# An attention and expert layer on one core: eight rounds in place of nine in the search for each expert's first tokens, without its small copies

## The chip, the core and the metric

The kernel runs on one core of a Trainium2 chip. The core has five engines that run side by side and wait for each other by semaphores: TensorE (PE in the profile; PEld is its weight load), VectorE (DVE), ScalarE (ACT), GpSimd (POOL) and SyncE (SP, which here only issues DMAs). The metric is the device time of one execution in microseconds. Three runs of the kernel before gave 555.17, 556.66 and 553.41 us; the median is 555.17 us.

## The reference

The input h has 4 sequences of 512 tokens of 256 numbers, 2048 tokens in all. It is normalised, and two branches of it are added to it: attention with 16 heads over compressed queries, keys and values, and a layer of 64 experts. Every token picks 8 experts, and every expert takes only the first 64 tokens that picked it, in the order of the tokens:

```python
xn = _layernorm(x)
q = rms_norm(h @ w_q_a, g_q_a) @ w_q_b          # 16 heads, 128 + 64 rotated
kv_nope, k_pe = split(h @ w_kv_a)               # 64 + 64 rotated
out = softmax(causal(q k^T * scale)) v @ w_o
topk_w, topk_idx = top_k(softmax(xf @ router_w.T), 8)
pos = (cumsum(onehot, axis=0) * onehot).sum(-1) - 1
valid = pos < CAP                               # CAP = 64: an expert's first 64 tokens
hmid = silu(xb @ w_gate) * (xb @ w_up);  yb = hmid @ w_down
x = x + attention + scatter(yb * topk_w)
```

What the change touches is the way to `pos < CAP`: for each of 64 experts the list of its first 64 tokens.

## The kernel before

The program has four stages. In the first (to about 73 us of the span) the input is normalised, multiplied by the small weights, and the heads' weights are combined. The second, the query stage (about 73 to 188 us), makes the rotated and transposed queries of all tokens and heads. The third (to 508 us) is attention, with two experts' work woven in per turn. The fourth adds everything up and writes it out.

The query stage is a loop of 64 steps, written out by hand on each engine (the functions `queries`). A step handles four heads of 128 tokens:

- PE: five products into PSUM (`project(i + 3)`, L1273), then four transposes (`q_t(i)`, L1280) of the rotated query. `project` runs three steps ahead; it waits until ACT has emptied its PSUM bank.
- DVE: `rotate(i + 3)` (L996) multiplies the freshly projected half by the sines; `q_low(i - 1)` (L1004) takes the low half of the transposed query out of PSUM. Between the two stands whatever else the step has been given.
- ACT: `four_heads(i + 2)` (L692) copies the projection out of PSUM, `q_high(i)` (L697) takes the high half of the transposed query.
- POOL: `rope(i)`, two instructions (L526 and L528), waits for `four_heads(i)`; PE's `q_t(i)` waits for it. Single steps of POOL also carry parts of the last keys (`key_rope`, `key_low`, L467 to L477).

The search for the first tokens lies in DVE's steps. `KEYT` holds on each of 128 partitions (64 experts, and for each expert two halves of the tokens) 1024 numbers: a number that falls with the token's place where the token chose the expert, and zero elsewhere. One round (`first_of_halves`) finds the eight largest of each partition (L1014, `dve.max` into `EIGHT`), replaces them by zero in `KEYT` (L1016, `match_replace`, in the trace a MATCH_VALUE_LOAD and a MATCH_REPLACE8) and copies them to their columns of the table `KM` (L1017). Ahead of each of the two operations stands a copy of one number into `small` (L1012), which carries the wait for the operation before. `TOP_STEPS` says at which of the 64 steps each half of a round stands. In the steps 48 to 55 `first_of_all` joins the two halves: one copy (L1022), then eight rounds on 64 partitions (L1024, L1027) into `K64`. SP writes `K64` to DRAM and reads it back in another layout as `KX`; at step 59 DVE waits for it (`row_numbers`, L1032).

Other pieces in DVE's steps: the low halves of the last compressed queries (`qa_low`, L918, steps 15, 18, 24 and 27) and the experts' shares (`expert_shares`, L978 to L985, steps 18 to 21). After `qa_low` of step 27 SP issues, one after the other, a transpose of those queries (L371), two transposes of keys (L361) and the write of the shares to `token_rows` (L381). At step 32 ACT waits for the landing of all of these before `q_high` (L743 to L746), since from there on the queries overwrite the places that these are read from; at step 48 it waits in the same way for the last round of the search (L749).

Of the kernel before, what the change touches and what calls it, by code (L numbers as in the profile page):

```python
# [8 lines left out]
F32 = mybir.dt.float32  # L9
# [5 lines left out]
P = 128  # L15
# [42 lines left out]

HORDER = sorted(range(NH), key=lambda hd: (pair_of(hd), hd))
PAIRS = E // 2  # L60
ROUNDS = 9


QORDER = (1, 2, 0, 3)
# [2 lines left out]
HEADS_BEFORE = [0, 0, 1, 2, 3, 4, 5, 6, 8, 9, 10, 11, 12, 13, 15, NH, NH]  # L67


TOP_STEPS = [9, 11, 13, 14, 16, 17, 23, 25, 26, 28, 29, 31, 33, 36, 39, 41, 44, 47]  # L70


def heads_at(j):
# [29 lines left out]
def mla_moe_kernel(nc, h, w_q_a, g_q_a, w_q_b, w_kv_a, g_kv_a, w_kv_b, w_o, router_w, w_gate, w_up,  # L103
# [7 lines left out]
    with ExitStack() as ctx:  # L111
# [19 lines left out]


        KM = sb("first_of_halves", [P, 8 * ROUNDS + CAP], F32)
        EIGHT = sb("eight_keys", [P, 8], F32)
        K64 = sb("first_of_all", [E, CAP], F32)
        KX = sb("first_by_slot", [P, PAIRS], F32)
        ROWNO = sb("slot_rows", [P, PAIRS], F32)
# [436 lines left out]
        def _(act):  # L574
# [140 lines left out]
            def queries():  # L715
                for i in range(4 * NB):
                    b, m = place(i)
                    if i == 6:
                        keys_by_expert()
                    if i + 2 < 4 * NB:  # L720
                        four_heads(i + 2, (i + 2) % 16)
                    if i == 1:
                        scale_root(3)
                    if i == 10:
                        keys_high(2)
                    if 2 <= i < 18:
                        shares_exp(i - 2)
                    if i in (13, 16, 19, 21):
                        qa_high((13, 16, 19, 21).index(i) + 12)
                    if 22 <= i < 30:  # L730
                        shares_out(2 * i - 44)
                        shares_out(2 * i - 43)
                    if i == 24:
                        keys_high(3)
                    if i == 4 * NB - 1:

                        act.wait_ge(s_proj, 4 * NB)
                        exps(0)
                    if m == 0 and b == 2:
                        act.wait_ge(s_qad[0], 80)  # L740
                        act.wait_ge(s_qad[1], 80)
                    if m == 0 and b == 0:
                        act.wait_ge(s_ktd, 128)  # L743
                        act.wait_ge(s_rowsd, 48)
                        for g in (2, 3):
                            act.wait_ge(s_qad[g], 80)  # L746
                    if m == 0 and b == 3:
                        act.wait_ge(s_moe0, 16)
                        act.wait_ge(s_tk, 3 * ROUNDS)  # L749
                    q_high(i, b, m)  # L750


# [66 lines left out]
        def _(dve):  # L819
# [188 lines left out]

            def first_of_halves(n, half):

                after(dve, s_tk, 3 * n + half)
                dve.tensor_copy(small[0:1, 48 + half:49 + half], cst[0:1, 0:1])  # L1012
                if half == 0:
                    dve.max(EIGHT[:, :], KEYT).then_inc(s_tk, 1)  # L1014
                else:
                    dve.match_replace(KEYT, EIGHT[:, :], KEYT, 0.0).then_inc(s_tk, 1)  # L1016
                    dve.tensor_copy(KM[:, n * 8:n * 8 + 8], EIGHT[:, :]).then_inc(s_tk, 1)  # L1017

            def first_of_all(n):
                if n == 0:  # L1020
                    dve.wait_ge(s_tk, 3 * ROUNDS)
                    dve.tensor_copy(KM[0:E, 8 * ROUNDS:], KM[E:P, 0:CAP]).then_inc(s_tk, 1)  # L1022
                dve.wait_ge(s_tk, 3 * ROUNDS + 1 + n)
                dve.max(K64[:, 8 * n:8 * n + 8], KM[0:E, :]).then_inc(s_first, 1)  # L1024
                if n < 7:
                    dve.wait_ge(s_first, n + 1)
                    dve.match_replace(KM[0:E, :], K64[:, 8 * n:8 * n + 8], KM[0:E, :], 0.0).then_inc(s_tk, 1)  # L1027
# [437 lines left out]
```

## Time and profile before

| what | value |
|---|---|
| median of three runs | 555.17 us |
| the profiled execution, its own time | 555.63 us |
| its span, first to last instruction | 553.8 us |
| PE busy over the span | 512.8 us (93%) |
| DVE busy | 418.1 us (75%) |
| ACT busy | 358.9 us (65%) |
| POOL busy | 331.4 us (60%) |
| granted TensorE clock | 1.00 throughout |

Busy shares are averages over four stages with different limits. The change lies in the query stage, so that stage has to be read by itself: which engine never stands still there, what releases the others, and what the idle time between them adds up to.

### The profile page before, as it was taken

The page shows a single profiled execution, that of the slowest core. Times are in us where ns is not written, and L with a number is a line of the kernel's source. Part 1 is how long each engine was busy: PE and PEld are TensorE (multiplying, and loading weights), DVE is VectorE, ACT ScalarE, POOL GpSimd, SP SyncE. Part 2 cuts the span into 40 slices and gives each one's busy share as a digit, 9 for nine tenths or more (in the row PEclk, how much of TensorE's full clock was granted, in tenths as well). Part 3 has the DMA queues.
Part 4 walks back from the last instruction along what each step waited for, and adds up shares of the span by engine and source line. Part 5 has one row for each costly group of instructions (what it writes and reads, how often), then busy time and mean ns, then how long its engine had stood idle before and what let it go on. Part 6 is the DMA issues. An engine that isn't in the chain of part 4 may idle for free.

```text
span 553.8 us, 12088 instructions
## 1 busy us (share of the span) xinstructions
PE 512.8 (93%) x4010; PEld 349.8 (63%) x4010; DVE 418.1 (75%) x1141; ACT 358.9 (65%) x1120; POOL 331.4 (60%) x480
## 2 busy tenths in 40 slices
PE   1999978988999698999999999999999999999997
PEld 1555535544565466677656677666776666777886
DVE  4488788999998787877878778788787888784031
ACT  2577677877767566877767777677776776874000
POOL 0112358988999535766556666555665555764195
PEclk9999999999999999999999999999999999999999
DMA  8997230023300403534334353333433434423772
GB/s 241 266 363 238 49 67 11 11 43 65 83 2 3 104 8 78 120 75 108 87 79 104 78 118 78 88 95 78 103 92 87 96 78 74 109 40 84 234 250 67
DMA packets 75963, 56.10 MB, mean 101 GB/s; under 512 B 28288, under 2 KB 74240, under 8 KB 75776
## 3 DMA queue, kind: packets, MB, share of 16 engines
q1 hardware_dynamic: 68752, 45.51, 29.7%
q0 software_dynamic: 6144, 9.44, 10.2%
q8 instruction: 33, 0.54, 0.4%
q10 hardware_dynamic: 1008, 0.39, 0.3%
q14 instruction: 26, 0.21, 0.1%
HBM read 38.82 MB, written 13.34 MB: 94 GB/s over the span
## 4 chain that ended last, share of the span: by engine, by line
PE 66%; DVE 19%; ACT 4%; POOL 4%; issue 3%; DMA 3%; SPq 0%; DVEq 0%; ACTq 0%
PE psum L1334 14%; PE psum L1345 10%; PE psum L1424 8%; PE psum L1313 5%; PE psum L1314 5%; PE psum L1315 5%; PE psum L1365 4%; PE psum L1273 4%; DVE small L1087 3%; DVE queries L1004 3%; POOL work L509 2%; PE psum L1204 2%; PE psum L1280 2%; PE psum L1375 2%; DVE work L996 2%
## 5 line engine op out<-in xcount | busy, mean ns | idle before, releaser
L509 POOL TENSOR_SCALAR work<-work,small 128x32 f32<-128x32 f32 (+15 forms) x224 | 111.0, 504 | 113.5 <-DVE small L1093 113.1
L760 ACT ACTIVATE work<-psum,small 128x512 f32<-128x512 f32 (+3 forms) x256 | 132.1, 526 | 12.6 <-DVE small L1087 11.6
L1087 DVE TENSOR_REDUCE small<-psum 128x2 f32<-128x832 f32 (+15 forms) x128 | 92.4, 722 | 35.9 <-PE psum L1317 33.6
L1334 PE MATMUL psum<-constants,work 128*128 128x128 f32 x640 | 96.3, 280 | 5.0 <-POOL work L509 3.7
L1334 PEld LDWEIGHTS psum<-constants,work 128*128 128x128 f32 x640 | 69.2, 141 | 33.3 <-issue 16.4
L1345 PE MATMUL psum<-work,values 128*64 128x256 f32 x640 | 80.8, 381 | 2.5 <-DVE work L1104 1.9
L1273 PE MATMUL psum<-work 128*128 128x512 f16 x320 | 79.0, 379 | 1.2 <-ACT queries L606 1.2
L768 ACT ACTIVATE work<-psum 128x512 f32<-128x512 f32 (+3 forms) x128 | 56.1, 438 | 35.2 <-PE psum L1334 34.9
L1104 DVE COPY work<-psum 128x512 f32<-128x512 f32 (+3 forms) x128 | 62.1, 485 | 17.3 <-PE psum L1334 15.1
L1313 PE MATMUL psum<-keys_t,queries 128*128 128x448 f16 (+15 forms) x256 | 69.9, 279 | 2.5 <-DVE queries L1004 1.4
L1314 PE MATMUL psum<-keys_t,queries 128*128 128x448 f16 (+15 forms) x256 | 69.9, 279 | 0.0
L1315 PE MATMUL psum<-keys_t,queries 128*128 128x448 f16 (+15 forms) x256 | 69.9, 279 | 0.0
L1345 PEld LDWEIGHTS psum<-work,values 128*64 128x64 f32 x640 | 44.9, 137 | 26.8 <-DVE work L1104 9.7
L516 POOL DMA_INDIRECT moe_sums<-work,indices x32 | 51.7, 1617 | 8.7 <-issue 5.6
L526 POOL TENSOR_TENSOR work<-work,constants 128x256 f32<-128x256 f32 x64 | 46.9, 733 | 12.4 <-ACT work L692 12.3
L692 ACT ACTIVATE work<-psum 128x512 f32<-128x512 f32 x64 | 38.3, 601 | 22.0 <-DVE work L996 21.8
L760 ACT ACTIVATION_READ_ACCUMULATOR work<-psum,small 128x1 f32 x256 | 52.1, 204 | 0.0
L528 POOL TENSOR_TENSOR work<-work 128x256 f32<-128x256 f32 x64 | 46.8, 731 | 5.0
L1317 PE MATMUL psum<-causal_mask,identity_bf 128*128 128x32 bf16 (+3 forms) x256 | 49.4, 199 | 0.0
L1280 PE MATMUL psum<-constants,work 128*128 128x128 f32 x256 | 39.7, 278 | 9.0 <-POOL work L528 8.6
L1273 PEld LDWEIGHTS psum<-work 128*128 128x128 f16 x320 | 31.2, 98 | 25.9 <-issue 1.8
L1280 PEld LDWEIGHTS psum<-constants,work 128*128 128x128 f32 x256 | 28.5, 141 | 28.3 <-POOL work L528 26.0
(141 smaller groups left out, 948.9 us busy)
## 6 DMA issues: line engine op xcount, KB each, us to landing
work<-in_L_ffn_w_gate_dram SPq DMA_DIRECT2D x32, 192.0 KB, 2.8
work<-in_L_ffn_w_up_dram SPq DMA_DIRECT2D x32, 192.0 KB, 3.6
work<-in_L_ffn_w_down_dram SPq DMA_DIRECT2D x32, 192.0 KB, 3.9
moe_sums<-queries SPq DMA_DIRECT2D x1, 4224.0 KB, 20.2
work<-moe_sums SPq DMA_DIRECT2D x8, 512.0 KB, 7.6
queries<-in_L_attn_h_dram SPq DMA_DIRECT2D x4, 512.0 KB, 12.1
queries<-in_L_attn_w_o_dram SPq DMA_DIRECT2D x2, 1024.0 KB, 17.2
token_rows<-work SPq DMA_DIRECT2D x1, 2048.0 KB, 8.1
```

Source lines behind the costliest of these rows:

```text
L509: pool.tensor_scalar(x, x, rinv[:, g % 4, s:s + 1], 1.0, ALU.mult, ALU.mult).then_inc(s_nrm[s], 1)
L760: ins = act.activation(PR[g % 4][:, s, 0:n], bank[:, 2 * (g % 2) + s, 0:n], ACT.Exp, bias=nmax[:, g % 4, s:s + 1], accum_out=sums[:, g % 4 ...
L768: act.activation(PT[:, c, 1, 0:n], bank[:, 5, 0:n], ACT.Copy).then_inc(s_pte[1], 1)
L1087: dve.tensor_reduce(nmax[:, g % 4, :], bank[:, x:x + 2, 0:keys(t)], AX.X, ALU.max, negate=True)\
L1104: dve.tensor_copy(PT[:, c, 0, 0:n], bank[:, 4, 0:n]).then_inc(s_pte[0], 1)
L1273: ins = pe.matmul(bank[:, n, :], x, w[c], start=(k == 0), stop=(k == 4))
L1280: ins = pe.transpose(bank[:, 4 + m % 4, k * P:(k + 1) * P], QR[m % 4][:, k, :], ident)
L1313: pe.matmul(o[:, 0:nk], q[0], k[0], start=True, stop=False)
L1314: pe.matmul(o[:, 0:nk], q[0], k[1], start=False, stop=False)
L1315: pe.matmul(o[:, 0:nk], q[1], k[0], start=False, stop=True)
L1334: ins = pe.transpose(bank[:, 4 + s, k * P:(k + 1) * P], PR[g % 4][:, s, k * P:(k + 1) * P], ident)
L1345: ins = pe.matmul(bank[64 * s:64 * s + 64, 6, 0:2 * P], V[:, b * QB + k, :], PT[:, :, s, k * P:(k + 1) * P], start=(k == 0), stop=(k == bl ...
```

## The change

`ROUNDS` goes from 9 to 8, so the search does sixteen operations of 1024 numbers instead of eighteen. `dve.max` writes its eight numbers straight into the columns of `KM`, and `match_replace` takes them from there: the buffer `EIGHT` and its copy are gone. The copies of a single number are gone too; the waits now stand on the `max` or the `match_replace` itself. `TOP_STEPS` is a new list of sixteen steps. `KM` is eight columns narrower, and the counts that others wait for go from three a round to two.

```diff
-ROUNDS = 9
+ROUNDS = 8
-TOP_STEPS = [9, 11, 13, 14, 16, 17, 23, 25, 26, 28, 29, 31, 33, 36, 39, 41, 44, 47]
+TOP_STEPS = [9, 11, 13, 16, 17, 23, 25, 28, 30, 32, 34, 36, 38, 41, 44, 47]
-        EIGHT = sb("eight_keys", [P, 8], F32)
                     if m == 0 and b == 3:
                         act.wait_ge(s_moe0, 16)
-                        act.wait_ge(s_tk, 3 * ROUNDS)
+                        act.wait_ge(s_tk, 2 * ROUNDS)
             def first_of_halves(n, half):
-                after(dve, s_tk, 3 * n + half)
-                dve.tensor_copy(small[0:1, 48 + half:49 + half], cst[0:1, 0:1])
+                after(dve, s_tk, 2 * n + half)
                 if half == 0:
-                    dve.max(EIGHT[:, :], KEYT).then_inc(s_tk, 1)
+                    dve.max(KM[:, n * 8:n * 8 + 8], KEYT).then_inc(s_tk, 1)
                 else:
-                    dve.match_replace(KEYT, EIGHT[:, :], KEYT, 0.0).then_inc(s_tk, 1)
-                    dve.tensor_copy(KM[:, n * 8:n * 8 + 8], EIGHT[:, :]).then_inc(s_tk, 1)
+                    dve.match_replace(KEYT, KM[:, n * 8:n * 8 + 8], KEYT, 0.0).then_inc(s_tk, 1)
             def first_of_all(n):
                 if n == 0:
-                    dve.wait_ge(s_tk, 3 * ROUNDS)
+                    dve.wait_ge(s_tk, 2 * ROUNDS)
                     dve.tensor_copy(KM[0:E, 8 * ROUNDS:], KM[E:P, 0:CAP]).then_inc(s_tk, 1)
-                dve.wait_ge(s_tk, 3 * ROUNDS + 1 + n)
+                dve.wait_ge(s_tk, 2 * ROUNDS + 1 + n)
```

Only DVE's list of instructions changes. The changed file is one line shorter above these functions, so L996 and L1004 of before are L995 and L1003 after it, L918 is L917, and `max` and `match_replace` are L1012 and L1014.

DVE's list in steps 13 to 16 before (L996 is `rotate`, L1004 `q_low`, L918 `qa_low` of step 15):

```order
L1014 MAX eight_keys<-queries 128x8
L1004 TENSOR_TENSOR queries<-psum,queries 128x4x4x32
L996 TENSOR_TENSOR work<-psum,constants 128x256
L1012 COPY small<-constants 1x1
L1016 MATCH_REPLACE queries<-eight_keys,queries 128x1024
L1017 COPY first_of_halves<-eight_keys 128x8
L1004 TENSOR_TENSOR queries<-psum,queries 128x4x4x32
L996 TENSOR_TENSOR work<-psum,constants 128x256
L918 SCALAR_TENSOR_TENSOR queries<-queries 128x256
L1004 TENSOR_TENSOR queries<-psum,queries 128x4x4x32
L996 TENSOR_TENSOR work<-psum,constants 128x256
L1012 COPY small<-constants 1x1
```

And the same steps of the changed kernel:

```order
L1012 MAX first_of_halves<-queries 128x8
L1003 TENSOR_TENSOR queries<-psum,queries 128x4x4x32
L995 TENSOR_TENSOR work<-psum,constants 128x256
L1003 TENSOR_TENSOR queries<-psum,queries 128x4x4x32
L995 TENSOR_TENSOR work<-psum,constants 128x256
L917 SCALAR_TENSOR_TENSOR queries<-queries 128x256
L1003 TENSOR_TENSOR queries<-psum,queries 128x4x4x32
L995 TENSOR_TENSOR work<-psum,constants 128x256
L1014 MATCH_REPLACE queries<-first_of_halves,queries 128x1024
L1003 TENSOR_TENSOR queries<-psum,queries 128x4x4x32
```

The replacement of the second round has moved from step 14 to step 16, step 14 has nothing but its own two operations, and both kinds of copy are gone.

DVE's list in steps 25 to 27 before, up to the `qa_low` behind which SP's transposes stand:

```order
L1012 COPY small<-constants 1x1
L1016 MATCH_REPLACE queries<-eight_keys,queries 128x1024
L1017 COPY first_of_halves<-eight_keys 128x8
L1004 TENSOR_TENSOR queries<-psum,queries 128x4x4x32
L996 TENSOR_TENSOR work<-psum,constants 128x256
L1012 COPY small<-constants 1x1
L1014 MAX eight_keys<-queries 128x8
L1004 TENSOR_TENSOR queries<-psum,queries 128x4x4x32
L996 TENSOR_TENSOR work<-psum,constants 128x256
L918 SCALAR_TENSOR_TENSOR queries<-queries 128x256
```

The same steps of the changed kernel:

```order
L1012 MAX first_of_halves<-queries 128x8
L1003 TENSOR_TENSOR queries<-psum,queries 128x4x4x32
L995 TENSOR_TENSOR work<-psum,constants 128x256
L1003 TENSOR_TENSOR queries<-psum,queries 128x4x4x32
L995 TENSOR_TENSOR work<-psum,constants 128x256
L917 SCALAR_TENSOR_TENSOR queries<-queries 128x256
```

Step 25 has the fourth round's `max` where the fourth round's replacement stood, and step 26 has none of the search. In front of this `qa_low` the search now has four `max` and three `match_replace`; before it had five and four, with four copies to `KM` and nine of a single number.

## Rows read from the trace of the kernel before

**Rows 1.** Windows of the query stage: length, busy us per engine (instructions), clock, DMA
```profile
93.80:138.90 45.10, 40.40 (x226) 22.33 (x225) 44.94 (x94) 34.98 (x92) 40.01 (x57) 1.00 0.18 39
138.90:159.10 20.20, 20.20 (x120) 11.88 (x119) 20.14 (x42) 14.55 (x28) 18.85 (x27) 1.00 0.20 52
```

**Rows 2.** Chain that ended last, 93.8 to 138.9 us: shares by engine and line
```profile
by line: issue 10.9%; DVE queries L1004 10.2%; DVE work L996 10.1%; PE psum L1273 9.6%; DVE eight_keys L1014 7.4%; POOL work L528 6.6%; ACT work L692 6.4%; POOL work L526 6.4%; DVE queries L1016 6.2%; PE psum L1280 4.8%; DVE queries L978 3.
```

**Rows 3.** Groups by line, DVE, 93.8 to 161 us: xcount, busy us, mean ns, idle
```profile
L1014 DVE MAX8 eight_keys<-queries 128x8 f32<-128x1024 f32 x9 | 10.8, 1205 | 0.0
L1016 DVE MATCH_REPLACE8 queries<-eight_keys,queries 128x1024 f32<-128x1024 f32 x9 | 10.8, 1197 | 0.0
L1017 DVE COPY first_of_halves<-eight_keys 128x8 f32<-128x8 f32 x9 | 4.2, 472 | 0.0
L918 DVE SCALAR_TENSOR_TENSOR queries<-queries 128x256 f16<-128x256 f32 x4 | 2.5, 616 | 0.0
L1012 DVE COPY small<-constants 1x1 f32<-1x1 f32 x18 | 2.4, 131 | 0.0
L978 DVE SCALAR_TENSOR_TENSOR queries<-queries 128x512 f32<-128x512 f32 x2 | 1.8, 878 | 0.0
```

**Rows 4.** Timeline of DVE, steps 13 and 14: start us, duration us, instruction
```profile
100.42 0.13 DVE L1012 COPY small<-constants 1x1 f32<-1x1 f32 x1
100.48 1.21 DVE L1014 MAX8 eight_keys<-queries 128x8 f32<-128x1024 f32 x1
101.62 0.66 DVE L1004 TENSOR_TENSOR queries<-psum,queries 128x512 f16<-128x512 f32 x1
102.21 0.40 DVE L996 TENSOR_TENSOR work<-psum,constants 128x256 f32<-128x256 f32 x1
102.54 0.13 DVE L1012 COPY small<-constants 1x1 f32<-1x1 f32 x1
...
102.67 1.20 DVE L1016 MATCH_REPLACE8 queries<-eight_keys,queries 128x1024 f32<-128x1024 f32 x1
103.79 0.55 DVE L1017 COPY first_of_halves<-eight_keys 128x8 f32<-128x8 f32 x1
104.26 0.68 DVE L1004 TENSOR_TENSOR queries<-psum,queries 128x512 f16<-128x512 f32 x1
```

**Rows 5.** Timeline of POOL at the same place
```profile
103.59 0.72 POOL L528 TENSOR_TENSOR work<-work 128x256 f32<-128x256 f32 x1
```

**Rows 6.** Groups by line, POOL, 91.51 to 138.87 us (steps 9 to 35)
```profile
L526 POOL TENSOR_TENSOR work<-work,constants 128x256 f32<-128x256 f32 x27 | 19.9, 738 | 3.2 <-ACT work L692 3.2
...
L477 POOL TENSOR_TENSOR queries<-queries 128x256 f16<-128x256 f32 x2 | 1.8, 895 | 0.0
L477 POOL TENSOR_TENSOR queries<-values,queries 128x256 f16<-128x256 f32 x2 | 1.3, 672 | 0.0
```

**Rows 7.** Timelines of DVE, SP and ACT from step 27 to step 32
```profile
128.37 0.73 DVE L918 SCALAR_TENSOR_TENSOR queries<-queries 128x256 f16<-128x256 f32 x1
...
132.97 0.58 SPq L381 DMA_DIRECT2D token_rows<-queries  x1
...
137.11 0.60 ACT L697 ACTIVATE queries<-psum 128x512 f16<-128x512 f32 x1 [0.54 <-DMA token_rows<-queries]
```

**Rows 8.** Timeline of DVE, steps 48, 55 and 59
```profile
162.53 0.76 DVE L1022 COPY first_of_halves<-first_of_halves 64x64 f32<-64x64 f32 x1
163.33 0.29 DVE L1024 MAX8 first_of_all<-first_of_halves 64x8 f32<-64x136 f32 x1
163.66 0.08 DVE L1027 MATCH_VALUE_LOAD first_of_halves<-first_of_all,first_of_halves 64x8 f32 x1
...
174.01 0.28 DVE L1024 MAX8 first_of_all<-first_of_halves 64x8 f32<-64x136 f32 x1
...
181.65 0.24 DVE L1032 TENSOR_SCALAR slot_empty<-first_by_slot,constants 128x32 f32<-128x32 f32 x1 [3.06 <-DMA first_by_slot<-first_tokens]
```

**Rows 9.** Timeline of DVE, an eight-number operation that waits for the one before
```profile
83.36 0.65 DVE L844 TENSOR_TENSOR queries<-queries 128x8 f32<-128x8 f32 x1
```

## The prediction

> **What bounds the kernel now.** The page's busy shares put PE first over the whole span, but the change lies in the query stage, so I read that stage alone: windows first, then the chain, then the groups of DVE and POOL, then single steps. In the first window, from step 9 to about step 34, PE is busy for 40.40 of 45.10 us, so it stands still for 4.7 us; DVE is busy for 44.94, practically always; in the second window PE is busy for all of its 20.20 us [rows 1]. Its 120 matmuls there are nine a step (five products, four transposes), so PE needs 20.20 / 120 x 9 = 1.515 us a step. The chain of the first window is mixed: DVE's `q_low` and `rotate` 10% each, the search's `max` and `match_replace` 7.4% and 6.2%, PE's products 9.6%, POOL's two instructions 6.6% and 6.4% [rows 2]. The reader is to see two things: DVE is the engine with no air up to about step 34, and behind it nothing has much air either. The change can take out of this stage what DVE's load makes PE and POOL wait, and no more.
>
> **What leaves DVE.** I count from start to start, since a DVE instruction's recorded duration overlaps the next one. A single-number copy: 100.42 to 100.48, 0.06 us, though it lasts 0.13. `max`: 100.48 to 101.62, 1.14. `match_replace` with its load: 102.54 to 103.79 less the copy's 0.06, 1.19. The copy to `KM`: 103.79 to 104.26, 0.47, which is its duration of 0.55 less 0.08 [rows 4]. The nine copies last 4.2 us in all, so they cost 4.2 - 9 x 0.08 = 3.5, 0.39 each [rows 3]. A step's own two operations take 0.59 (101.62 to 102.21) and 0.33 (102.21 to 102.54), 0.92 together [rows 4]. So DVE loses 1.14 + 1.19 + 3.5 + 18 x 0.06 = 6.9 us of 93.8 to 161.
>
> Why a copy of eight numbers lasts 0.55 us: it starts at 103.79 and ends at 104.34, and the POOL instruction beside it started at 103.59 and ended at 104.31 [rows 4, 5]. It sat until POOL was done. The Trainium skill (SBUF — State Buffer, Who interferes with whom) says that an f32 copy inside SBUF can use a mode in which it and GpSimd block each other for a whole instruction; the trace agrees with it here (0.03 us between the two ends). By that rule alone each copy would cost up to a whole POOL instruction, 0.72 us, and the saving would be 9 x 0.72 = 6.5 in place of 3.5; I keep the measured mean.
>
> **What of it lies on the path, by stretches.** Steps 9 to 26: gone are one `max`, one `match_replace`, four copies and nine single-number copies: 1.14 + 1.19 + 4 x 0.39 + 9 x 0.06 = 4.4 us. So DVE could reach step 27 4.4 us earlier. Two others bound what follows.
> - POOL in this stretch waits 3.2 us for ACT's `four_heads`, which itself waits for `rotate`; the rest of the time it works [rows 6]. Without those waits POOL is late next. Its instructions are also stretched where it meets DVE: two `key_low` of 895 ns against 672 for their like, 0.45 us, and 27 `rope` of 738 ns against 0.72, 0.5 us [rows 5, 6]. So POOL can come 3.2 to 4.1 us earlier. I take 3.6, the middle, since the copies that met it are gone but the two-input operations are not.
> - PE can come 4.7 us earlier at most [rows 1], so it is not the nearest bound.
> - SP's transposes and the write of the shares stand behind `qa_low` of step 27, and ACT's `q_high` of step 32 waits for their landing: from 128.37 to 137.11, 8.7 us, with the write issued at 132.97; ACT waits 0.54 us for it today [rows 7]. The changed kernel doesn't shorten those 8.7 us, it starts them 4.4 us earlier. Steps of 1.515 on PE put five steps into 7.6 us, so this wait grows by some tenths once PE and POOL run without gaps; since it moves by 4.4 and POOL by 3.6, it should not come after POOL. It is the cover that I trust least.
>
> Steps 28 to 47: the search is denser in the changed list up to step 37 (three `match_replace`, two `max`): ten steps need 10 x 0.92 + 3 x 1.19 + 2 x 1.14 = 15.05 us of DVE, 1.51 a step against PE's 1.515. It just fits, and steps 38 to 47 (two of each) need 13.9, 1.39 a step. PE had no idle time in the second window [rows 1], so nothing is won here: 0. If DVE's own two operations took 0.1 us longer a step, ten steps would lose 1 us; the lead that DVE brings from step 27 covers most of that.
>
> Steps 47 to 59: from the last round on DVE runs without a pause into `first_of_all`, so what leaves here counts fully: one copy and one single-number copy, 0.45 by the mean. The join's own copy (L1022) costs 0.80 from start to start, for 64 numbers, while the larger `max` behind it costs 0.33 [rows 8]; it too may sit behind POOL, and half a microsecond could go or stay. Bounds 0.1 and 0.95; I take 0.5. From the last `max` (174.01 + 0.28) to `row_numbers` (181.65) are 7.4 us of DMA there and back, for 3.06 of which DVE waits [rows 8]; nothing in it changes, so whatever is won before is passed on whole, and everything behind, attention included, moves with it.
>
> Sum: 3.6 + 0 + 0.5 = 4.1 us. Against the profiled execution's own 555.63 us that is 551.5. That execution lies 0.46 us above the median of 555.17, so I predict 551.1 for a median.
>
> **The rivals.**
> 1. *Other operations meet POOL instead.* The same blocking can take the four `qa_low` (616 ns mean) and two share operations (878 ns) [rows 3]: these read two inputs from SBUF. The page named above, in the same section, counts such operations among those that contend with GpSimd. If each came to wait as long as a copy did, 0.39 us, DVE would lose 6 x 0.39 = 2.3 of the 4.4; 2.1 stay, with the smallest end term (0.1) 2.2: 553.0. For it: their means are well above the 0.40 us of `rotate`, which has as many numbers [rows 4]. Against: those means already hold such waits, so they can as well get shorter.
> 2. *Everything passes on.* All 6.9 us: 548.3. For it: DVE has no air in either window. Against: PE idles only 4.7 us in the first window and not at all in the second [rows 1].
> 3. *Slower.* The single-number copies bore the waits. If a `max` or `match_replace` that bears its wait itself starts only when everything before has settled, the price is at most that of the nearest row, an operation of eight numbers that takes 0.65 us [rows 9]; sixteen of them are 10.4 us, 3.5 more than is saved: 558.7. It decides from 6.9 / 16 = 0.43 us each, in the steps 9 to 47. Against: the load behind the first `max` of the join bears its wait itself and starts 0.04 us after the end of that (163.33 + 0.29 to 163.66) [rows 8]. The Trainium skill (VectorE: DVE Perf Modes, The DRAIN you can't avoid) says that a semaphore between DVE operations costs nothing extra, and the 0.04 us agree.
>
> **How the numbers follow.** The forecast's case (a gain of 2.8 to 5.6) gets 0.65, rival 1 (with a gain between 1 and 2.8) 0.22, rival 2 0.08, rival 3 0.05. What this measurement can tell from no change is about 0.5%, 2.8 us, so faster means below 552.4. Of the forecast's 0.65 I give 0.61 to faster, as run-to-run noise takes the rest; of rival 1 0.03; rival 2 is faster as a whole: 0.72. Rival 3 gives 0.04 to slower and 0.01 to the same; the same is then 0.24. The forecast's own ends are POOL's 3.2 + 0.1 and PE's 4.7 + 0.95, so 549.5 to 551.9 at the median; the three runs lie 3.3 us apart, so I add about 0.7 below for a median, and above I go past rival 1's 553.0 by 1: 548.8 to 554.0.
>
> **What would show it.** In the profile after: POOL's wait for `four_heads` in steps 9 to 35 below 1 us in place of 3.2; PE idle in a first window shorter by 3 to 4 us; `max` to next instruction 1.14 and `match_replace` with load 1.19 without a gap ahead of them; ACT's wait for the share write at step 32 a little above 0.54; DVE's wait at `row_numbers` near 3.06. The prediction is wrong if the `qa_low` and share operations grow by over 1 us in total (rival 1), if gaps stand ahead of the sixteen operations (rival 3), or if the wait at step 32 grows past 1.5 us, which would mean that SP's queue, not POOL, sets the pace there.

## The result, and the profile after

| | before | after | ratio [95%] |
|---|---|---|---|
| median | 555.63 us (17 runs) | 552.85 us (17 runs) | 0.9942 [0.9924, 0.9960] |
| profiled execution, own time | 555.63 us | 551.22 us | |
| its span | 553.8 us | 549.4 us | |

The change makes the kernel 0.58% faster: 3.2 us of 555.63, by the interval 2.2 to 4.2. The ratio leaves out one slow run of the kernel before, 637.97 us, and it is not the quotient of the medians, which lie 2.8 us apart. The forecast was 4.1 us.

The windows of the query stage after, each begun and ended at the same work as before: from `rotate` of step 9 to POOL's `rope` of step 35, and from there to `rope` of step 47. Columns: length, busy us per engine (instructions), clock, share of DMA, GB/s.
```profile
94.16:136.30 42.14, 39.29 (x224) 22.42 (x223) 40.79 (x74) 35.77 (x92) 40.26 (x57) 1.00 0.21 46
136.30:154.24 17.94, 17.94 (x108) 11.37 (x107) 16.97 (x31) 13.33 (x24) 17.00 (x25) 1.00 0.18 49
```
Before, the same two stretches took 45.05 and 18.37 us (the first is that of [rows 1] less 0.05). The first window is 2.91 us shorter and the second 0.43. DVE had no air [rows 1]; now it stands still for 42.14 - 40.79 = 1.35 us and 17.94 - 16.97 = 0.97. POOL's work did not shrink with the window: 40.26 us, against 40.01 [rows 1].

The groups of POOL in steps 9 to 35 after (mean ns, and the idle time just before them), against [rows 6]:
```profile
L525 POOL TENSOR_TENSOR work<-work,constants 128x256 f32<-128x256 f32 x27 | 20.5, 761 | 0.0
L527 POOL TENSOR_TENSOR work<-work 128x256 f32<-128x256 f32 x27 | 19.9, 738 | 2.1
L476 POOL TENSOR_TENSOR queries<-values,queries 128x256 f16<-128x256 f32 x2 | 1.8, 895 | 0.0
```
The 3.2 us in which POOL waited for ACT's `four_heads` are gone to the last tenth, but the first instruction of a `rope` takes 761 ns in place of 738. The 2.1 us of idle time are 0.08 us in each step, in which the second instruction waits for the first.

The chain that ended last, 94.16 to 139.2 us, shares by engine and line, against [rows 2]:
```profile
by line: POOL work L527 32.9%; POOL work L525 31.3%; PE psum L1270 15.8%; PE psum L1277 7.3%; POOL queries L476 6.6%; issue 3.0%; POOL queries L466 1.8%; POOL queries L470 1.5%
```
Before, DVE, PE, ACT and POOL shared it; now POOL has 74% of it, and DVE is not in it at all. POOL's pieces end at 128.92, and from there on the chain is PE's, which shows no idle time any more. POOL shows none either, and the part on the prediction shows whose pace it is.

DVE's timeline after, the first two operations of the search, against [rows 4]:
```profile
94.16 0.43 DVE L995 TENSOR_TENSOR work<-psum,constants 128x256 f32<-128x256 f32 x1 [0.49 <-PE psum L1270]
94.50 1.22 DVE L1012 MAX8 first_of_halves<-queries 128x8 f32<-128x1024 f32 x1
95.64 0.67 DVE L1003 TENSOR_TENSOR queries<-psum,queries 128x512 f16<-128x512 f32 x1
...
97.19 0.42 DVE L995 TENSOR_TENSOR work<-psum,constants 128x256 f32<-128x256 f32 x1
97.54 0.08 DVE L1014 MATCH_VALUE_LOAD queries<-first_of_halves,queries 128x8 f32 x1
97.60 1.21 DVE L1014 MATCH_REPLACE8 queries<-first_of_halves,queries 128x1024 f32<-128x1024 f32 x1
98.73 0.68 DVE L1003 TENSOR_TENSOR queries<-psum,queries 128x512 f16<-128x512 f32 x1
```
`max` costs 95.64 - 94.50 = 1.14 us from start to start and `match_replace` with its load 98.73 - 97.54 = 1.19, as before; `rotate` gives way after 0.34 and 0.35 us, against 0.33 [rows 4]. Nothing stands ahead of either.

At the end of the search, the join's copy, its last `max` and `row_numbers`, against [rows 8]:
```profile
159.64 0.67 DVE L1019 COPY first_of_halves<-first_of_halves 64x64 f32<-64x64 f32 x1
...
170.92 0.28 DVE L1021 MAX8 first_of_all<-first_of_halves 64x8 f32<-64x128 f32 x1
...
178.28 0.34 DVE L1029 TENSOR_SCALAR slot_empty<-first_by_slot,constants 128x32 f32<-128x32 f32 x1 [2.61 <-DMA first_by_slot<-first_tokens]
```
From the start of the last `max` to `row_numbers` are 7.36 us, against 181.65 - 174.01 = 7.64; DVE waits 2.61 of them, against 3.06.

The profiled pair differs by 4.4 us of span. The first `row_max` of attention comes 90.74 us behind `rotate` of step 9 before and 87.14 after: 3.60 us are the query stage's. The remaining 0.8 lie outside it, in stages that the change does not touch.

### The profile page after: what moved, and what is told of

Same layout as the page of the kernel before. It is cut to its first block, busy times and chain, and to the rows that moved or that the text cites. A ratio compares the mean times of both kernels' runs of the same rounds, so it can differ in the third digit from the quotient of the medians.

```text
span 549.4 us, 12058 instructions
## 1 busy us (share of the span) xinstructions
PE 512.0 (93%) x4010; PEld 351.7 (64%) x4010; DVE 412.1 (75%) x1111; ACT 360.2 (66%) x1120; POOL 331.5 (60%) x480
## 4 chain that ended last, share of the span: by engine, by line
PE 65%; DVE 15%; POOL 9%; DMA 4%; ACT 3%; issue 3%; SPq 1%; DVEq 0%; ACTq 0%
PE psum L1331 14%; PE psum L1342 11%; PE psum L1421 8%; PE psum L1310 5%; PE psum L1311 5%; PE psum L1312 5%; PE psum L1362 4%; PE psum L1270 4%; DVE small L1084 3%; POOL work L527 3%; POOL work L525 3%; DMA queries<-in_L_attn_w_kv_b_dram 2%; POOL work L508 2%; DVE queries L1003 2%; PE psum L1372 2%
## 5 line engine op out<-in xcount | busy, mean ns | idle before, releaser
L1331 PEld LDWEIGHTS psum<-constants,work 128*128 128x128 f32 x640 | 69.1, 141 | 33.2 <-issue 16.3
L696 ACT ACTIVATE queries<-psum 128x512 f16<-128x512 f32 x64 | 38.0, 596 | 14.3 <-PE psum L1277 13.8
L1277 PEld LDWEIGHTS psum<-constants,work 128*128 128x128 f32 x256 | 30.1, 140 | 23.2 <-POOL work L527 16.6
```

The lines of the kernel that those rows point to most:

```text
L1277: ins = pe.transpose(bank[:, 4 + m % 4, k * P:(k + 1) * P], QR[m % 4][:, k, :], ident)
L1331: ins = pe.transpose(bank[:, 4 + s, k * P:(k + 1) * P], PR[g % 4][:, s, k * P:(k + 1) * P], ident)
```

## The experiments

All marks below are read from the one profiled execution of each kernel, in us from the start of `rotate` of step 9. Where two kernels do the same up to a mark, they agree within 0.04 us (step 35 before and in e3, after and in e7). The ratios are against the kernel before on the same chip: 556.24 us for e1, e3, e4 and e5, 556.46 for e2, e6, e7 and e9, 556.10 for e8 and e10. Those of e2, e3 and e9 can't be told from 1, so what these three gave is read from the marks alone. "Gain" is against the kernel before, and the last gain is the sum of the three stretches: steps 9 to 35 (ends at POOL's `rope` of step 35), 35 to 47 (ends at `rope` of 47), and from there to the first `row_max`. "Stretch" is what POOL's 128x256 operations of steps 9 to 35 last over 0.73 us each, summed.

| kernel | POOL's wait, stretch | gain to 35 | 35 to 47 | to `row_max` | in all | time's ratio [95%] |
|---|---|---|---|---|---|---|
| before | 3.18, 1.01 | | | | | |
| after | 0.00, 1.56 | 2.91 | 0.43 | 0.26 | 3.60 | 0.9942 [0.9924, 0.9960] |
| e1_straight | 1.16, 1.63 | 1.38 | 0.47 | 0.15 | 2.00 | 0.9973 [0.9953, 0.9994] |
| e3_eight | 3.15, 0.97 | 0.04 | -0.02 | 0.98 | 1.00 | 0.9982 [0.9964, 1.0001] |
| e4_old_steps | 1.23, 1.43 | 1.62 | 0.47 | 0.70 | 2.79 | 0.9955 [0.9934, 0.9976] |
| e5_new_steps | 0.00, 1.59 | 2.79 | -0.29 | 0.22 | 2.72 | 0.9961 [0.9943, 0.9978] |
| e2_no_single | 3.14, 0.46 | 0.60 | 0.45 | -0.18 | 0.87 | 0.9986 [0.9964, 1.0007] |
| e9_reduce | 1.94, 1.38 | 0.92 | 0.46 | 0.05 | 1.43 | 0.9981 [0.9956, 1.0006] |
| e8_short_shares | 0.00, 0.70 | 3.80 | 0.42 | 0.25 | 4.47 | 0.9922 [0.9889, 0.9954] |
| e6_pool_room | 0.70, 1.40 | 3.62 | 0.43 | 0.26 | 4.31 | 0.9927 [0.9899, 0.9956] |
| e7_early_join | 0.00, 1.52 | 2.92 | 0.41 | 2.05 | 5.38 | 0.9891 [0.9864, 0.9919] |
| e10_all | 0.77, 1.27 | 3.81 | 0.44 | 2.06 | 6.31 | 0.9859 [0.9823, 0.9894] |

**The keys straight to their table, and nothing else.** The kernel before, with nine rounds, the single-number copies and the old steps:
```
-                    dve.max(EIGHT[:, :], KEYT).then_inc(s_tk, 1)
+                    dve.max(KM[:, n * 8:n * 8 + 8], KEYT).then_inc(s_tk, 1)
...
-                    dve.match_replace(KEYT, EIGHT[:, :], KEYT, 0.0).then_inc(s_tk, 1)
-                    dve.tensor_copy(KM[:, n * 8:n * 8 + 8], EIGHT[:, :]).then_inc(s_tk, 1)
+                    dve.match_replace(KEYT, KM[:, n * 8:n * 8 + 8], KEYT, 0.0).then_inc(s_tk, 1)
```


> The kernel before, with one part of the change: max writes straight into KM, the nine copies to KM are gone; nine rounds, the old steps and the single-number copies stay. The measure is the query stage in the profile, from rotate of step 9 to the start of the third row_max: 95.99 us before, 92.40 us in the changed kernel. Theory (DVE's time passes on only as far as POOL and PE wait for it): the four copies of steps 9 to 26 cost 1.4 us from start to start and pass on, of the other five only the last counts, 0.2 to 0.4, and the join's copy may give 0 to 0.6: stage 93.7 to 94.4 us, kernel 0.3 to 0.4% faster. Rival (all that DVE loses passes on): 3.5 us, stage 92.5 us.

Measured: 554.34 us, against 556.24 for the kernel before on that chip. The nine copies, 3.5 us of DVE by the working, give 2.00 us at the first `row_max`, and POOL's wait falls from 3.18 to 1.16. The third `row_max`, by which I had put the expectation, came at 94.78, outside it; by then the granted clock had fallen in this profile (last section). The first `row_max` lies ahead of that fall, and so all marks in the table are its. Of the 1.16 us that POOL still waits, 0.44 stand ahead of `rope` of step 35, behind SP's queue (see e4).

**Eight rounds, and nothing else.** The kernel before with the last round cut off:
```
-ROUNDS = 9
+ROUNDS = 8
-TOP_STEPS = [9, 11, 13, 14, 16, 17, 23, 25, 26, 28, 29, 31, 33, 36, 39, 41, 44, 47]
+TOP_STEPS = [9, 11, 13, 14, 16, 17, 23, 25, 26, 28, 29, 31, 33, 36, 39, 41]
```


> The kernel before with eight rounds in place of nine and the first sixteen of its old steps, so that the round at steps 44 and 47 is gone; both kinds of copies stay. Theory: nothing changes in front of step 27, so the stage up to step 42 keeps its length; steps 44 and 47 were bound by PE, and only the lag that DVE takes from step 47 into the join (2.37 us in place of 1.52) goes: 0.9 us, with 0.5 to either side for the join's copy: stage 94.6 to 95.6 us. Rival (all passes on): 1.14 + 1.19 + 0.39 + 0.12 = 2.8 us, stage 93.2 us.

Measured: 555.20 us. Nothing at step 35 (45.01 against 45.05) and nothing at step 47: the round that goes lies in steps 44 and 47, and POOL's `rope` of steps 45 to 49 goes at 1.49 us a step in both kernels. What it gives, 0.98, comes behind step 47: the join starts 0.84 us earlier, as expected, and its copy is shorter. DVE there, the join's copy, in this kernel:
```profile
162.09 0.19 DVE L1022 COPY first_of_halves<-first_of_halves 64x64 f32<-64x64 f32 x1
162.32 0.29 DVE L1024 MAX8 first_of_all<-first_of_halves 64x8 f32<-64x128 f32 x1
```
and POOL beside it:
```profile
162.10 0.78 POOL L526 TENSOR_TENSOR work<-work,constants 128x256 f32<-128x256 f32 x1
```
The copy took 0.19 us in place of 0.76 [rows 8]: it began 0.01 us ahead of POOL's instruction. Before, it began at 162.53, 0.01 us behind this one of POOL's, and ended 0.05 us after it:
```profile
162.52 0.72 POOL L528 TENSOR_TENSOR work<-work 128x256 f32<-128x256 f32 x1
```
In the changed kernel it began at 159.64, again behind one of POOL's, and ended at 160.31, just after it:
```profile
159.54 0.72 POOL L527 TENSOR_TENSOR work<-work 128x256 f32<-128x256 f32 x1
```
Half a microsecond hangs on 0.02 us in the order of the two. The third `row_max` (96.06) was no gain, since the granted clock had fallen by then (last section).

**The changed kernel on the old steps.** All of the change but the new list:
```
-TOP_STEPS = [9, 11, 13, 16, 17, 23, 25, 28, 30, 32, 34, 36, 38, 41, 44, 47]
+TOP_STEPS = [9, 11, 13, 14, 16, 17, 23, 25, 26, 28, 29, 31, 33, 36, 39, 41]
```


> The changed kernel with the first sixteen of the old steps in place of its new list: eight rounds, no copies of either kind, but five max and four match_replace in steps 9 to 26 again. Theory: in those steps DVE loses only 4 x 0.39 + 9 x 0.06 = 2.1 us against before, less than the 2.9 that POOL could take, so rope of step 35 comes 2.1 us earlier and not 2.9; at the end 0.9 to 1.2 more, since step 47 is bare: stage 92.7 to 93.3 us. Rival (placing is nothing, the removed instructions are all): the changed kernel's 92.4 us or less.

Measured: 553.92 us. The first window gains 1.62 (2.1 expected) in place of 2.91, and POOL still waits 1.23 us for ACT. The last 0.46 of it, ahead of `rope` of step 35, stand behind SP's queue: ACT's `four_heads` for that step comes behind the `q_high` of step 32 that waits for the share write. ACT at step 32, and POOL at step 35:
```profile
135.38 0.60 ACT L696 ACTIVATE queries<-psum 128x512 f16<-128x512 f32 x1 [1.43 <-DMA token_rows<-queries]
136.54 0.73 POOL L525 TENSOR_TENSOR work<-work,constants 128x256 f32<-128x256 f32 x1 [0.46 <-ACT work L691]
```
So where the operations stand is worth 1.3 us in the first window; 0.44 of it comes back behind step 47, since the last round of the old list is through at step 41. The third `row_max`, at 94.78, lies outside what was expected, and so does that of e5 at 94.90; in both the granted clock had fallen ahead of it, as in e1.

**Eight rounds on the new steps, copies as before.** The counterpart, in the kernel before:
```
-ROUNDS = 9
+ROUNDS = 8
-TOP_STEPS = [9, 11, 13, 14, 16, 17, 23, 25, 26, 28, 29, 31, 33, 36, 39, 41, 44, 47]
+TOP_STEPS = [9, 11, 13, 16, 17, 23, 25, 28, 30, 32, 34, 36, 38, 41, 44, 47]
```


> The kernel before with eight rounds and the new list of steps; both kinds of copies stay. Theory: in steps 9 to 26 DVE loses one max, one match_replace, one copy to KM and two single-number copies, 2.8 us, which is about what POOL can take (2.9 in the changed kernel): rope of step 35 comes 2.6 to 2.9 us earlier, at the end 0 to 0.3: stage 93.0 to 93.4 us, so most of the whole change by this alone, and the parts (this one and the straight write) add up to more than the change. Rival (the copies are the change's larger half, 4.6 of 6.9 us of DVE): under 2 us here, stage over 94.0 us.

Measured: 554.11 us. POOL's wait is gone by this alone, and the first window gains 2.79 of the whole change's 2.91. Between steps 35 and 47 this kernel loses 0.29 where the whole change wins 0.43: the list is dense there, and each copy counts. With the copies' part (e1) the sum would be 2.00 + 2.72 = 4.72, against 3.60 for the whole: each of the two takes POOL's wait away, and it can go only once.

**No single-number copies.** The kernel before without one line:
```
-                dve.tensor_copy(small[0:1, 48 + half:49 + half], cst[0:1, 0:1])
```


> The kernel before without its eighteen single-number copies; the waits stand on max and match_replace, all else stays. Measure: query stage from rotate of step 9 to the start of the first row_max, 90.74 us before, 87.14 in the changed kernel. Theory: nine copies of 0.06 us in steps 9 to 26 pass on and one at the end: 90.74 - 0.6 = 90.1 us, with 0.5 to either side from where the KM copies now meet POOL. Rival (rival 3 of the prediction, an operation that bears its wait itself starts late): each max and match_replace has a gap ahead of it, up to 0.65 us, stage over 91 us.

Measured: 555.89 us; the first `row_max` comes at 89.87, 0.87 earlier by the mark, though the whole time can't tell it from none. The timeline of DVE, where `max` now bears its wait itself:
```profile
93.25 0.42 DVE L996 TENSOR_TENSOR work<-psum,constants 128x256 f32<-128x256 f32 x1 [0.49 <-PE psum L1272]
93.59 1.22 DVE L1013 MAX8 eight_keys<-queries 128x8 f32<-128x1024 f32 x1
94.73 0.67 DVE L1004 TENSOR_TENSOR queries<-psum,queries 128x512 f16<-128x512 f32 x1
```
It starts 0.34 us behind `rotate`, which is what `rotate` takes, and it costs 1.14. Rival 3 (0.43 us more for each) finds nothing here. Removing the line costs nothing and gives little.

**A reduction in place of the copy.** The kernel before, the same eight numbers moved by another instruction, to see whether the copy's time is work or a wait:
```
-                    dve.tensor_copy(KM[:, n * 8:n * 8 + 8], EIGHT[:, :]).then_inc(s_tk, 1)
+                    dve.tensor_reduce(KM[:, n * 8:n * 8 + 8], EIGHT[:, :].unsqueeze(2), AX.X, ALU.max).then_inc(s_tk, 1)
```


> The kernel before with the copy of eight numbers to KM done by another instruction, a maximum over one element (tensor_reduce), which moves the same eight numbers; nothing is left out. Theory (the copy waits for POOL because an f32 copy inside SBUF uses the ports that POOL uses; a reduction does not): each of the nine lasts about the same short time, 0.10 to 0.20 us, whatever POOL does, instead of 0.15 to 0.72; stage (rotate of step 9 to first row_max) 1.4 to 2.0 us shorter than 90.74, close to the 88.74 without any copy. Rival (the copy waits for the match_replace in front of it to settle, or for its own wait): the reduction lasts as long as the copy did, 0.47 us in the mean, and the stage stays at 90.7.

Measured: 555.23 us. One source line, all its executions: durations in ns, shortest, median and longest, then the first and last start. Before:
```profile
L1017 DVE COPY first_of_halves<-eight_keys x9: 150/549/721, 98.5 to 160.7; 128x8 f32<-128x8 f32 x9
```
and with the reduction:
```profile
L1017 DVE TENSOR_REDUCE first_of_halves<-eight_keys x9: 138/139/141, 97.5 to 158.6; 128x8 f32<-128x8 f32 x9
```
Same line, same operands, same POOL beside it: the copy takes anything between 150 ns and a whole instruction of POOL (0.72 us), the reduction always about 139. All nine copies of before end 0.02 to 0.03 us behind the end of an instruction of POOL that began ahead of them. So most of the copy's 0.39 us was a wait for POOL. The Trainium skill (SBUF — State Buffer, Who interferes with whom) says that on trn2 a `tensor_reduce` never contends with GpSimd; the nine durations agree. The gain, 1.43, is most of what e1 gave with no instruction there.

**The share operations cut short.** The changed kernel, in which the two operations that mask the shares treat 8 of 64 experts (the shares of the other 56 stay unmasked, so this leaves computation out):
```
-                    ex = EX[:, 8 * step:8 * step + 8, :]
-                    link(dve.scalar_tensor_tensor(out=ex, in0=SELK[:, :, step, :], scalar=1.0, in1=ex, op0=ALU.min,
+                    ex = EX[:, 8 * step:8 * step + 8, 0:8]
+                    link(dve.scalar_tensor_tensor(out=ex, in0=SELK[:, :, step, 0:8], scalar=1.0, in1=ex, op0=ALU.min,
```


> The changed kernel with the two share products of steps 18 and 19 (two SBUF inputs, 1.08 us each) on 8 of 64 experts; the other 56 experts' shares are not masked, so the weights differ. Theory (POOL sets the pace of steps 9 to 35, and these two stretch it): POOL's instructions beside them, 1.12, 0.90 and 1.18 us long where their like take 0.67 and 0.73, go back to those; what POOL's instructions of these steps last over 0.73 goes from 1.56 us in all to 0.4 to 0.8, and rope of step 35 comes at 40.9 to 41.5 us after rotate of step 9 in place of 42.14. Rival (the stretches come from something else): both numbers stay, since DVE's own saving of 1.6 us is not on the path.

Measured: 551.84 us. POOL in the changed kernel, where these two meet it:
```profile
110.05 1.12 POOL L476 TENSOR_TENSOR queries<-values,queries 128x256 f16<-128x256 f32 x1
111.13 0.90 POOL L525 TENSOR_TENSOR work<-work,constants 128x256 f32<-128x256 f32 x1
112.11 0.72 POOL L527 TENSOR_TENSOR work<-work 128x256 f32<-128x256 f32 x1
112.79 1.18 POOL L525 TENSOR_TENSOR work<-work,constants 128x256 f32<-128x256 f32 x1
```
and DVE beside it:
```profile
109.56 1.08 DVE L977 SCALAR_TENSOR_TENSOR queries<-queries 128x512 f32<-128x512 f32 x1
110.68 0.77 DVE L917 SCALAR_TENSOR_TENSOR queries<-queries 128x256 f16<-128x256 f32 x1
...
112.31 1.08 DVE L977 SCALAR_TENSOR_TENSOR queries<-queries 128x512 f32<-128x512 f32 x1
```
POOL at the same work with the short operations:
```profile
110.35 0.67 POOL L476 TENSOR_TENSOR queries<-values,queries 128x256 f16<-128x256 f32 x1
110.98 0.90 POOL L525 TENSOR_TENSOR work<-work,constants 128x256 f32<-128x256 f32 x1
111.96 0.72 POOL L527 TENSOR_TENSOR work<-work 128x256 f32<-128x256 f32 x1
112.65 0.73 POOL L525 TENSOR_TENSOR work<-work,constants 128x256 f32<-128x256 f32 x1
```
The 1.12 falls to 0.67 and the 1.18 to 0.73; the 0.90 stays, beside an unchanged `qa_low`. In sum the stretch falls by 0.86 us and step 35 comes 0.89 earlier. What these two operations of DVE put on POOL, the stage pays in full.

**More room on POOL.** The changed kernel with the last part of POOL's rotation of the keys, so far spread over steps 8 to 17, all at step 8:
```
-                if i in (8, 11, 14, 17):
-                    key_rope(3, i // 3 - 2)
+                if i == 8:
+                    for part in range(4):
+                        key_rope(3, part)
```


> The changed kernel with POOL's four key_rope instructions of steps 8, 11, 14 and 17 all at step 8, where POOL stands still for 1.56 us today: 1.5 us of POOL's work leave steps 11 to 17. If POOL alone sets the pace of steps 9 to 35 (42.14 us to rope of step 35 in the changed kernel), that becomes 40.6 us. If SP's queue behind qa_low of step 27 is next (its landing lets q_high of step 32 go), rope of step 35 gains only 0.3 to 0.7 and ACT waits 0.5 to 1.2 us for the landing of the share write. If DVE is the bound, nothing changes (under 0.2). My theory is the second: POOL is the bound by half a microsecond, then SP's queue.

Measured: 551.48 us. Step 35 comes at 41.43, 0.71 earlier than in the changed kernel, though the work moved out of the stretch is about 1.6 us (two operations of 0.45, one of 0.73). ACT's timeline at step 32:
```profile
133.43 0.60 ACT L697 ACTIVATE queries<-psum 128x512 f16<-128x512 f32 x1 [1.04 <-DMA token_rows<-queries]
```
With POOL earlier, the landing of the share write is late for ACT, as expected. But that is not what holds POOL: it has no wait between step 32 and step 35. Its 0.70 us of waits for `four_heads` lie earlier, 0.43 at step 24 and 0.27 at step 27, where ACT waits for DVE's `rotate`. POOL at step 24:
```profile
116.43 0.72 POOL L525 TENSOR_TENSOR work<-work,constants 128x256 f32<-128x256 f32 x1 [0.43 <-ACT work L692]
```
So it is DVE that stands within a microsecond behind POOL. The number expected (0.3 to 0.7) nearly came out, for another reason than the one given.

**The join earlier.** The changed kernel, with the last rounds closer together and `first_of_all` from step 46 on:
```
-TOP_STEPS = [9, 11, 13, 16, 17, 23, 25, 28, 30, 32, 34, 36, 38, 41, 44, 47]
+TOP_STEPS = [9, 11, 13, 16, 17, 23, 25, 28, 30, 32, 34, 36, 38, 40, 42, 44]
...
-                    if last and m < 8:
-                        first_of_all(m)
+                    if 46 <= i < 54:
+                        first_of_all(i - 46)
```


> The changed kernel with the search packed two steps apart to its end (last replacement at step 44 in place of 47) and the join in steps 46 to 53 in place of 48 to 55. Theory: the last max comes about 3 us earlier, the 7.1 us of DMA there and back end before DVE comes to row_numbers, its wait of 2.61 us goes to 0 to 0.3, and PE has no long gap at the end of the stage: stage (rotate of step 9 to first row_max) 87.14 - 2.0 to 2.6 = 84.5 to 85.2 us. DVE needs 1.51 us a step up to step 44, so the steps in between keep their length. Rival (DVE falls behind in the denser steps, or PE's own 1.515 us a step are the bound to the end): 86.5 us or more.

Measured: 549.61 us. DVE at `row_numbers`:
```profile
175.66 0.30 DVE L1029 TENSOR_SCALAR slot_empty<-first_by_slot,constants 128x32 f32<-128x32 f32 x1
175.88 0.17 DVE L1030 TENSOR_SCALAR slot_rows<-first_by_slot 128x32 f32<-128x32 f32 x1
176.09 0.70 DVE L1031 TENSOR_TENSOR slot_rows<-slot_rows,slot_empty 128x32 f32<-128x32 f32 x1
```
The wait of 2.61 us is gone; `row_numbers` starts 2.70 earlier than in the changed kernel, the first `row_max` only 1.78 earlier, at 85.36, just outside what I had expected (84.5 to 85.2). While DVE waited, POOL's last `rope` had run out; now one runs from 176.01 to 176.74, and the 32-number operation at 176.09 sits behind it, 0.70 us in place of 0.19. The two operations for the indices behind that one last 0.69 in place of 0.23.

**All together.** e7 and e6 in one, with `qa_low` moved as well, so that the share write starts earlier:
```
-                    if i in (15, 18, 24, 27):
-                        qa_low((15, 18, 24, 27).index(i) + 12)
+                    if i in (15, 18, 22, 24):
+                        qa_low((15, 18, 22, 24).index(i) + 12)
```


> The changed kernel with three further moves: the search to step 44 and the join in steps 46 to 53 (e7), POOL's key_rope all at step 8 (e6), and qa_low of steps 24 and 27 at steps 22 and 24, so that SP's queue starts earlier. Theory: without SP's queue in the way POOL gains its whole 1.5 us, rope of step 35 at 40.6 to 41.0 us (41.43 with e6 alone), ACT does not wait for the share write at step 32, and the stage to the first row_max is 85.36 - 1.1 to 1.5 = 83.9 to 84.3 us; the kernel 0.2% faster than e7. Rival (DVE becomes the bound once POOL has room, since qa_low now stands among the search's operations): rope of step 35 at 41.4 or later, stage 84.7 or more.

Measured: 548.49 us, 1.4% under the kernel before and the fastest here. The first `row_max` comes at 84.43 and step 35 at 41.24, both between what was expected and what the rival was to give; step 35 is only 0.19 ahead of e6. The wait for the share write is gone (ACT's `q_high` of step 32 waits for PE alone), but POOL's waits are those of e6: 0.45 at step 24 and 0.32 at step 27. So SP's queue was not in the way. ACT's timeline behind the share operations:
```profile
116.22 0.60 ACT L692 ACTIVATE work<-psum 128x512 f32<-128x512 f32 x1 [0.71 <-DVE work L996]
```
and POOL right behind it:
```profile
116.90 0.73 POOL L525 TENSOR_TENSOR work<-work,constants 128x256 f32<-128x256 f32 x1 [0.45 <-ACT work L692]
```
So with more room on POOL, DVE bounds a part of the first window again, in e6 as here.

## Why the prediction was right, and where it was off

The direction, the time (551.1 forecast, 552.85 measured, inside the range) and the mechanism of the first window came out: POOL waited for what DVE's load held back, and once that wait is gone POOL sets the pace. The chain after shows it, and e6 and e8 test it: less work or less stretch on POOL makes the stage shorter at once. Two things come on top. The forecast was reckoned from the 555.17 of three runs; from the 555.63 of seventeen it would be 551.5. And by the prediction's own line for "faster", a median below 552.4, the result falls under "the same", to which it gave 0.24 against 0.72; the interval of the seventeen runs excludes no change even so. Term by term, in us:

| stretch | forecast | measured |
|---|---|---|
| steps 9 to 35 | 3.6 | 2.91 |
| steps 35 to 47 | 0 | 0.43 |
| step 47 to the first `row_max` | 0.5 | 0.26 |
| sum | 4.1 | 3.60 |

That the sum is closer than its largest term is luck: 0.43 came where the forecast had nothing.

- *What was mis-sized is POOL's 3.6.* I took POOL's wait of 3.2 and added 0.4, the middle of what its stretched instructions could give back. They gave nothing back. POOL's own time in the stretch (its length less its wait) was 45.05 - 3.18 = 41.87 before and is 42.14 after, 0.27 more: 3.18 - 0.27 = 2.91. The lower bound of 3.2 was none, since I let the stretch only shrink. It grew from 1.01 to 1.56: this much of POOL's time now goes to meetings with DVE's two-input operations, 0.86 of it to the two share operations (e8). Of these 0.55 more, 0.28 came back: the seven instructions that had waited now start 0.04 us each ahead of the end of the one before. Before, the first share operation fell into a pause of POOL and lasted 0.67 us; after, it met POOL, and the two lasted 1.08 and 1.12 (e8). DVE and POOL before:
```profile
111.73 0.67 DVE L978 SCALAR_TENSOR_TENSOR queries<-queries 128x512 f32<-128x512 f32 x1
112.51 0.99 POOL L526 TENSOR_TENSOR work<-work,constants 128x256 f32<-128x256 f32 x1 [0.85 <-ACT work L692]
```
The second one met POOL in both kernels. That it is the missing pause that makes the meetings more is read from these rows, and not tested by itself. It is rival 1 in kind, not as worded: the operations that meet POOL cost DVE little (`qa_low` and the share operations last 4.22 us in all before and 4.56 after, far from the 1 us more that was to show rival 1); they cost POOL.
- *Steps 35 to 47 were not at zero, and the step that failed there is the bound.* PE shows as busy all the time in both kernels, but the stretch fell from 18.37 to 17.94, which is less than twelve times the 1.515 us that I worked out as PE's need (18.18). So PE's modelled busy time [rows 1] held some waiting. POOL in the changed kernel:
```profile
139.30 0.73 POOL L525 TENSOR_TENSOR work<-work,constants 128x256 f32<-128x256 f32 x1
140.11 0.73 POOL L527 TENSOR_TENSOR work<-work 128x256 f32<-128x256 f32 x1
140.79 0.74 POOL L525 TENSOR_TENSOR work<-work,constants 128x256 f32<-128x256 f32 x1
```
A `rope` takes 1.49 to 1.50 us from start to start, none of them waits, and twelve are the 17.94. Before, POOL waited for ACT at three of these steps, 0.33 us in all, the longest at step 45:
```profile
154.26 0.73 POOL L526 TENSOR_TENSOR work<-work,constants 128x256 f32<-128x256 f32 x1 [0.16 <-ACT work L692]
```
The stretch lies between 17.90 and 17.96 in every run with less of the search's load on DVE there (all but e3 and e5); e3, which changes nothing ahead of step 44, has 18.39. So here too it is POOL that had something to win, and not PE that had nothing. No kernel with a shorter `rope` was run.
- *The end:* of the 0.5 came 0.26. The join's copy fell only from 0.76 to 0.67, since it still begins behind an instruction of POOL; in e3, where it begins ahead of one, it lasts 0.19.
- *Rival 2* (all 6.9 us) falls: e1 takes 3.5 us off DVE and gains 2.00, and the gains of e1 and e5 add to more than both have together.
- *Rival 3* falls by e2 and by the starts at 94.50 and 97.54.
- *The cover that I trusted least* held, barely: in the changed kernel SP issued the share write at 130.02 and went on at 134.07, and ACT's `q_high` of step 32 started at 134.24, after 0.44 us that the trace gives to PE. A little over 0.54 for the landing had been forecast; e6, where ACT waits 1.04 for it, shows how little was left. The cover came 3.2 us earlier and not 4.4: `qa_low` of step 27 stands at 31.34 us after `rotate` of step 9, against 34.55. And it did not hold in e2, e4 and e9, where ACT waits 1.27 to 1.43 us for the landing and POOL 0.32 to 0.46 behind it, ahead of `rope` of step 35.
- *DVE's wait at `row_numbers`*, forecast near 3.06, came out at 2.61: the way there and back did not stay as it was, 0.28 us of it went.

Of the 3.60 us at the first `row_max` the ratio shows 3.2 (2.2 to 4.2), the same within what can be told.

## What to carry to other kernels

An engine that gains air hands the stage to the next one, and the gain is that one's wait less what the two now do to each other: work out the wait, and let the second engine's own time grow as well as shrink. Parts that relieve the same wait don't add, so measure the last one on top of the others. A PE that shows as busy throughout can still be waiting: hold its pace against that of the engine beside it that has no wait at all. A small copy beside a busy POOL costs what is left of POOL's instruction; writing straight to the place, or moving the numbers by a reduction, takes that away.

## What the runs showed of the hardware that was not expected

- In some executions the granted clock falls from 2.4 to 1.2 GHz for some microseconds. In the changed kernel it did so ahead of the query stage (windows; columns as above, the clock third from the right):
```profile
40.00:42.00 2.00, 1.47 (x3) 0.72 (x4) 2.00 (x8) 0.69 (x2) 1.11 (x2) 0.58 1.08 386
42.00:44.00 2.00, 2.00 (x4) 0.94 (x4) 1.83 (x10) 0.00 (x0) 0.00 (x0) 0.56 0.54 192
44.00:46.00 2.00, 2.00 (x13) 1.12 (x12) 0.52 (x4) 1.74 (x7) 0.00 (x0) 1.00 0.36 126
```
PE had stood still for 0.60 us up to 39.27 and for 0.57 up to 40.53. In e3 it fell at the end of the query stage too, behind gaps of 1.39 and 1.43 us. PE's timeline there:
```profile
187.79 0.43 PE L1313 MATMUL psum<-keys_t,queries 128*128 128x448 f16 x1 [1.43 <-DVE queries L1004]
188.02 0.58 PE L1314 MATMUL psum<-keys_t,queries 128*128 128x448 f16 x1
```
From 188 to 192 the clock was 0.58. But the same gaps stand in the kernel before, where the clock was 1.00 throughout: 0.60 and 0.57 up to 40.44 and 41.70, and 1.40 and 1.43 at the end of the stage. There the same products take 0.35 us and not 0.58:
```profile
188.38 0.36 PE L1313 MATMUL psum<-keys_t,queries 128*128 128x448 f16 x1 [1.43 <-DVE queries L1004]
188.58 0.35 PE L1314 MATMUL psum<-keys_t,queries 128*128 128x448 f16 x1
```
So these gaps alone do not bring the fall; what decides it is not shown. None of the gain is owed to it: runs of both kernels have a mean clock of 0.994, and those at 0.996 to 0.998 have a median of 555.2 us before (the runs beside the experiments), 551.2 after and 548.8 in e10. But the spread of one kernel goes with it: after from 550.04 us (clock 1.0) to 554.99 (0.99).
- Whether a copy waits for POOL hangs on who begins first, down to 0.01 us (e3), and is worth half a microsecond.
- A two-input operation of DVE cut to an eighth of its numbers still lasts 0.61 us beside POOL, where its full length lasted 1.08, and 0.67 in a pause of POOL.
